# Weight halves kept in DRAM after the first chunk, and loaded as halves in the later chunks

## What was changed

In the first chunk every piece is loaded and split as before, and then the pair of halves (655 KB) is also stored to an internal DRAM tensor. In the later chunks there is no split: ACT and POOL skip it, and SyncE (SP) loads both halves of a piece with one DMA straight into its slot, once the product that last read the slot is done; TensorE waits for that DMA. The halves of a slot become one tile. The chunk loop becomes one chunk in line and a loop over three. GpSimd also gains one wait for the three parts of the spread queries, and counts on a semaphore that no engine waits for.

```diff
+        w_t = [sb(f"w{s}", [P, 2, PIECE], F32R) for s in range(SLOTS)]
+        w_hi_t = [t[:, 0, :] for t in w_t]
+        w_lo_t = [t[:, 1, :] for t in w_t]
...
+            def keep(slot, content):
+
+                sp.wait_ge(w_ok[slot], content + 1)
+                sp.dma_start(whole(halves, content + SLOT_BASE[slot]),
+                             f(w_t[slot][:, :, :]).rearrange("p h n -> p (h n)")).then_inc(kept[slot], 16)
+
+            def fetch(slot, content):
+
+                sp.dma_start(f(w_t[slot][:, :, :]).rearrange("p h n -> p (h n)"),
+                             whole(halves, content + SLOT_BASE[slot])).then_inc(w_here[slot], 16)
+
+            def used(use):
+                sp.wait_ge(ring_full[use[0]], use[1] + 1)
...
+                for i, piece in enumerate(order):
+                    load(*piece)
+                    if i >= RAWS:
+                        keep(*order[i - RAWS][2:4])
...
+            def next_head(c):
...
+                used(ring_use(c, "route", 1, 0))
+                fetch(8, 0)
+                after_base(9, 1)
...
+                after_base(10, 8)
...
+            def later_chunk(c):
+
+                def step(k, first=False):
+                    for slot, name in enumerate(("k", "v", "q0", "q1", "q2", "q3")):
+                        used(ring_use(c, "proj", name, k))
+                        fetch(slot, k + 1)
...
+                        for slot, name in ((10, "ho"), (6, "y0"), (7, "y1"), (8, "y2"), (9, "y3")):
+                            used(ring_use(c, "wo", name, k))
+                            fetch(slot, k + WO_FIRST[slot])
...
+            residual(0)
+            first_chunk()
+            for slot in range(SLOTS):
+                sp.wait_ge(kept[slot], CONTENTS[slot] * 16)
+            end(0)
+            with sp.Fori(1, CHUNKS) as c:
+                residual(c)
+                later_chunk(c)
+                end(c)
...
             def weights(c, s, content):
-                pe.wait_ge(w_ok[s], w_count(c, s, content))
+                if isinstance(c, int):
+                    pe.wait_ge(w_ok[s], content + 1)
+                else:
+                    pe.wait_ge(w_here[s], here_count(c, s, content))
...
             def split(c, part, j, slot, content, k=0):
 
+                if not isinstance(c, int):
+                    return
                 r, n = raw_use(c, part, j, k)
                 act.wait_ge(raw_full[r], (n + 1) * 16)
+                if not isinstance(content, int) or content > 0:
+                    act.wait_ge(kept[slot], content * 16)
                 copy(w_hi_t[slot][:, :], raw[r][:, :]).then_inc(w_hi_ok[slot], 1)
...
             def split(c, part, j, slot, content, k=0):
 
+                if not isinstance(c, int):
+                    return
                 r, n = raw_use(c, part, j, k)
-                pool.wait_ge(w_hi_ok[slot], w_count(c, slot, content))
+                pool.wait_ge(w_hi_ok[slot], content + 1)
                 lo(w_lo_t[slot][:, :], raw[r][:, :], w_hi_t[slot][:, :]).then_inc(w_ok[slot], 1)
...
                     last.then_inc(qx_ok, 1)
+                    pool.wait_ge(qx_ok, ((c * KC + hb) * 2 + q + 1) * 3)
+                    pool.sem_inc(p_past, 1)
```

More of the change, by code:

```diff
@@ L59 @@
 HEAD_ORDER = [8, 9, 0, 1, 10, 2, 3, 4, 5]
-LATE = 7
 STEP_ORDER = [0, 1, 2, 3, 4, 5, 10, 6, 7, 8, 9]
@@ L179, in then, with build @@
         self.eng.wait_ge(self.sem, self.base + self.n)
-def build(nc, xT, pos, idx, idx_tile, mask, bias, consts, stream, outT):
+def build(nc, xT, pos, idx, idx_tile, mask, bias, consts, stream, halves, outT):
     with ExitStack() as ctx:
@@ L188, in sem @@
             return ctx.enter_context(nc.semaphore(name))
-        w_hi_t = [sb(f"w_hi{s}", [P, PIECE], F32R) for s in range(SLOTS)]
-        w_lo_t = [sb(f"w_lo{s}", [P, PIECE], F32R) for s in range(SLOTS)]
+        w_t = [sb(f"w{s}", [P, 2, PIECE], F32R) for s in range(SLOTS)]
+        w_hi_t = [t[:, 0, :] for t in w_t]
+        w_lo_t = [t[:, 1, :] for t in w_t]
         raw = [sb(f"raw{r}", [P, PIECE]) for r in range(RAWS)]
@@ L249, in build @@
         w_ok = [sem(f"w_ok{s}") for s in range(SLOTS)]
+        kept = [sem(f"kept{s}") for s in range(SLOTS)]
+        w_here = [sem(f"w_here{s}") for s in range(SLOTS)]
         ld_const, ld_x, ld_pos, ld_idx = (sem(n) for n in ("ld_const", "ld_x", "ld_pos", "ld_idx"))
@@ L258, in build @@
         v_hi_ok, s_full, s_evac, smax, exp_ok = (sem(n) for n in ("v_hi_ok", "s_full", "s_evac", "smax", "exp_ok"))
+        p_past = sem("p_past")
         p_hi_ok, p_ok, pv_full, o_hi_ok, o_ok = (sem(n) for n in ("p_hi_ok", "p_ok", "pv_full", "o_hi_ok", "o_ok"))
@@ L268, in f, with here_count @@
             return ap.bitcast(F32)
-        def w_count(c, s, content):
-            return c * CONTENTS[s] + (content + 1)
+        def here_count(c, s, content):
+            return ((c - 1) * CONTENTS[s] + content + 1) * 16
         def step_of(c, k):
@@ L284, in _, with whole, load @@
         def _(sp):
-            def load(c, part, j, slot, content, k=0):
-                r, n = raw_use(c, part, j, k)
+            def whole(dram, at):
+                return dram[bass.ds(at, 1)].rearrange("o p n -> (o p) n")
+            def load(part, j, slot, content, k=0):
+                r, n = raw_use(0, part, j, k)
                 sp.wait_ge(raw_free[r], n + PRIMED)
[L288 to L293, removed]
+                sp.dma_start(raw[r][:, :], whole(stream, content + SLOT_BASE[slot])).then_inc(raw_full[r], 16)
+            def keep(slot, content):
[7 more added lines that the diff above has]
+                sp.wait_ge(ring_full[use[0]], use[1] + 1)
             sp.dma_start(cst[:, :], consts).then_inc(ld_const, 16)
@@ L311, in _, with first_chunk @@
             sp.dma_start(pos_i, chunk_of(pos, 0)).then_inc(ld_pos, 16)
-            load_head(0, "prologue")
-            with sp.Fori(0, CHUNKS) as c:
+            def first_chunk():
+                order = [("prologue", j, s, 0, 0) for j, s in enumerate(HEAD_ORDER)]
+                order += [("step", j, s, k + WO_FIRST[s] if s in WO_FIRST else k + 1, k)
+                          for k in range(KVH) for j, s in enumerate(STEP_ORDER)]
+                order += [("epi", j, s, KVH + WO_FIRST[s], 0) for j, s in enumerate(EPI_ORDER)]
+                order += [("b", s, s, hb + QKV2_FIRST + 1, hb) for hb in range(KC) for s in range(3)]
+                order += [("mid", j, s, content, 0) for j, (s, content) in enumerate(MID_PIECES)]
+                for i, piece in enumerate(order):
+                    load(*piece)
+                    if i >= RAWS:
+                        keep(*order[i - RAWS][2:4])
+                for piece in order[-RAWS:]:
+                    keep(*piece[2:4])
@@ new lines, in next_head, with after_base @@
+            def next_head(c):
+                def after_base(slot, n):
+                    sp.wait_ge(base_full, c * 8 + n)
+                    fetch(slot, 0)
+                used(ring_use(c, "route", 1, 0))
+                fetch(8, 0)
+                after_base(9, 1)
+                after_base(0, 3)
+                after_base(1, 4)
+                used(ring_use(c, "route", 1, 1))
+                fetch(2, 0)
+                sp.wait_ge(h_f_ok, c * 6 + 6)
+                sp.dma_start(pos_i, chunk_of(pos, c + 1)).then_inc(ld_pos, 16)
+                after_base(10, 8)
+                for slot, n in ((3, 5), (4, 6), (5, 7)):
+                    after_base(slot, n)
@@ new lines, in later_chunk @@
+            def later_chunk(c):
[3 more added lines that the diff above has]
+                        fetch(slot, k + 1)
+                    if first:
+                        used(ring_use(c, "lora", 2))
+                        fetch(10, 1)
+                        sp.wait_ge(base_full, c * 8 - 6)
+                        fetch(6, 0)
+                        used(ring_use(c - 1, "out2", 3))
+                        fetch(7, 0)
+                        for j in range(2):
+                            used(ring_use(c, "lora", j))
+                            fetch(8 + j, 1)
+                    else:
+                        for slot, name in ((10, "ho"), (6, "y0"), (7, "y1"), (8, "y2"), (9, "y3")):
+                            used(ring_use(c, "wo", name, k))
+                            fetch(slot, k + WO_FIRST[slot])
+                step(0, True)
+                with sp.Fori(1, KVH) as k:
+                    step(k)
+                for slot, name in ((10, "ho"), (6, "y0"), (7, "y1"), (8, "y2"), (9, "y3")):
+                    used(ring_use(c, "wo", name, KVH))
+                    fetch(slot, KVH + WO_FIRST[slot])
+                with sp.Fori(0, KC) as hb:
+                    for slot in range(3):
+                        used(ring_use(c, "b", slot, hb))
+                        fetch(slot, hb + QKV2_FIRST + 1)
+                used(ring_use(c, "wo", "y3", KVH))
+                fetch(10, 10)
+                for j in range(3):
```

(63 more changed lines are left out.)

## What the kernel has to compute

```python
x = x + attn(cond(x, mask, pos, idx, wq, wk, wv, wo, aq, bq, ...), w_q, w_k, w_v, w_o)
x = x + ffn(cond2(x, idx, W, Wr, A, B), W_base, b_base, W_router, A_stack, B_stack)
# every projection is a float32 product:
base = jnp.einsum('bti,io->bto', x, w)
return base + jnp.einsum('btr,bro->bto', jnp.einsum('bti,bir->btr', x, a[idx]), b[idx])
```

## Where the time went without the edit

| what | value |
|---|---|
| time, median of 3 | 2269.23 us |
| span of the profiled execution (its own time is not listed apart from it) | 2263.8 us |
| TensorE (PE) matmul busy | 1963.8 us, 87% |
| VectorE (DVE) busy | 1634.7 us, 72% |
| GpSimd (POOL) busy | 1356.9 us, 60%, of it low halves of weights 764.5 us |
| ScalarE (ACT) busy | 1040.4 us, 46%, of it high halves of weights 341.5 us (732 ns each) |
| DMA | 175.07 MB, 77 GB/s, queue q1 busy 25.7% of 16 engines |
| chain that ended last | DVE 41%, PE 22%, issue 17%, POOL 11%, ACT 6% |

### One profiled run, no edit

The page is one execution under the profiler, slowest core; times in us unless marked ns, Lnnn a source line. Parts: engine busy times, 40 slices in busy tenths (PEclk is TensorE's granted clock), DMA queues, the critical chain, the costliest instruction groups (busy, mean ns, idle before and its releaser), DMA issues.

```text
span 2263.8 us, 29294 instructions
## 1 busy us (share of the span) xinstructions
PE 1963.8 (87%) x8224; PEld 1560.0 (69%) x8224; DVE 1634.7 (72%) x2209; ACT 1040.4 (46%) x1692; POOL 1356.9 (60%) x933
## 2 busy tenths in 40 slices
PE   6899998887889999887888999987788899998877
PEld 5677776665667777665666777765566777776655
DVE  7777676785687777578578767748757777775874
ACT  3444344773344344476334434447533433444752
POOL 6666565763556656576356656666535665666654
PEclk9999999999999999999999999999999999999989
DMA  4322222112323223210232322321023222322103
GB/s 141 88 81 87 87 70 86 53 35 65 114 75 94 89 72 92 71 57 24 75 114 81 88 87 69 98 76 41 23 78 117 88 87 75 88 86 82 35 18 105
DMA packets 76545, 175.07 MB, mean 77 GB/s; under 512 B 9904, under 2 KB 10032, under 8 KB 75440
## 3 DMA queue, kind: packets, MB, share of 16 engines
q1 hardware_dynamic: 76464, 174.09, 25.7%
HBM read 169.86 MB, written 4.19 MB: 77 GB/s over the span
## 4 chain that ended last, share of the span: by engine, by line
DVE 41%; PE 22%; issue 17%; POOL 11%; ACT 6%; DVEq 1%; ACTq 1%; POOLq 0%; DMA 0%; SPq 0%
POOL w_lo L1203 7%; DVE r_cos L980 5%; PE att L350 5%; PE att L352 4%; PE att L351 4%; DVE r_sin L977 4%; DVE r_sin L976 4%; DVE p_lo L893 4%; DVE r_cos L975 4%; PE ring L350 3%; PE ring L351 3%; DVE sc L884 3%; PE ring L352 3%; DVE sc L862 2%; DVE y_acc L993 2%
## 5 line engine op out<-in xcount | busy, mean ns | idle before, releaser
L1203 POOL TENSOR_TENSOR w_lo<-raw,w_hi 128x640 fp32r<-128x640 f32 x479 | 764.5, 1596 | 407.5 <-ACT w_hi L599 323.6
L350 PE MATMUL ring<-act_hi,w_hi 128*128 128x512 f32 x1072 | 430.3, 401 | 70.6 <-DVE y_acc L993 49.7
L599 ACT ACTIVATE w_hi<-raw 128x640 fp32r<-128x640 f32 x479 | 341.5, 732 | 257.3 <-DMA raw<-in_stream 213.5
L351 PE MATMUL ring<-act_hi,w_lo 128*128 128x512 f32 x1072 | 421.2, 393 | 0.0
L352 PE MATMUL ring<-act_lo,w_hi 128*128 128x512 f32 x1072 | 420.5, 392 | 0.0
L350 PE MATMUL ring<-o_hi,w_hi 128*128 128x512 f32 x704 | 280.8, 399 | 32.1 <-DVE o_lo L1111 15.0
L350 PEld LDWEIGHTS ring<-act_hi,w_hi 128*128 128x128 f32 x1072 | 203.8, 190 | 141.4 <-issue 63.9
L352 PE MATMUL ring<-o_lo,w_hi 128*128 128x512 f32 x704 | 276.1, 392 | 0.0
L351 PE MATMUL ring<-o_hi,w_lo 128*128 128x512 f32 x704 | 276.0, 392 | 0.0
L1203 POOL TENSOR_TENSOR p_lo<-pT,p_hi 32x512 fp32r<-32x512 f32 x128 | 189.2, 1478 | 129.5 <-ACT p_hi L599 123.4
L862 DVE STREAM_TRANSPOSE sc<-att 32x512 f32<-32x512 f32 x128 | 92.0, 719 | 203.0 <-PE att L352 200.4
(11 more groups left out here) (142 smaller groups left out, 3624.9 us busy)
## 6 DMA issues: line engine op xcount, KB each, us to landing
raw<-in_stream SPq DMA_DIRECT2D x481, 320.0 KB, 2.9
x_res<-in_xT SPq DMA_DIRECT2D x4, 1024.0 KB, 7.4
out_T<-y_acc SPq DMA_DIRECT2D x4, 1024.0 KB, 5.9
r_cos<-in_xT SPq DMA_DIRECT2D x10, 256.0 KB, 4.0
r_sin<-in_xT SPq DMA_DIRECT2D x10, 256.0 KB, 4.8
sc<-in_idx SPq DMA_DIRECT2D x5, 256.0 KB, 5.6
pT<-in_pos SPq DMA_DIRECT2D x5, 256.0 KB, 2.8
cst<-in_consts SPq DMA_DIRECT2D x1, 94.5 KB, 1.9
```

Source lines behind the costliest of these rows:

```text
L350: nc.tensor.matmul(out, w[0], x[0], start=start, stop=False)
L351: nc.tensor.matmul(out, w[1], x[0], start=False, stop=False)
L599: return nc.scalar.activation(out, in_, ACT.Copy, scale=scale)
L1203: return nc.gpsimd.tensor_tensor(out, whole, f(hi), ALU.subtract)
```

## Forecast, written ahead of the run

TensorE was taken to set the pace in the steps. Gains of 7, 20 and 5 us make 32 us in each of three later chunks, 96 us; against 13 us more in the first chunk: 2186 us, range 2130 to 2240 us.

## Timing with the edit

Change in run time: -4.8%.

The kernel after took 2161.86 us (median of 4 runs, 2159.87 to 2164.07), the kernel before 2269.87 us beside it: a ratio of 0.9522, 95% interval 0.9509 to 0.9536. That is 4.8% faster; forecast were 2186 us in a range of 2130 to 2240 us. The profiled execution took 2164.07 us, with a span of 2162.0 us.

The account below looks back on a forecast made before the run.

Parts of the forecast that it names:

- TensorE sets the pace in the steps, one of its 2.7 idle us comes back, 7 us per chunk: Steps of later chunks: TensorE, busy 26.5 of 28.3 us, regains one of 2.7 us idle per 43 us step.
- 20 us per chunk from 905 to 1135 us (epilogue, second attention, routed layers): Later chunks: 11.5 us of GpSimd's low halves, 7 us of VectorE's excess and a few products make 20 us per chunk.
- the products that were forecast back at full clock: Second attention, at a clock of 0.94: a few products return to full clock, within the 20 us per chunk.
- VectorE's two-input operations are 1.79 us beside a busy GpSimd and 0.70 us beside an idle one, half of it on the path: From 905 to 1135 us: about half the excess of VectorE's subtractions and products on SBUF is on the path, 7 us.
- The head and the first step give 5 us: Head and first step of each later chunk: low halves come before other GpSimd work; 5 us gained per chunk.
- The first chunk costs 13 us for its stores: First chunk: 118 MB in 566 us keeps engines some 0.72 busy, loads arrive later, 13 us added.
- If stores and loads go one after another, the first chunk needs 220 us more: First chunk, rival: 3.7 us stores serial with 2.9 us loads, 785 us, kernel about 2390 us; chance of slower 0.10.
- Fetches stay hidden in later chunks: Later chunks: 11 x 655 KB per 43 us, DMA share 0.58; most fetches start a step ahead, so should stay hidden.

## Review

### Why the prediction was right in its sum and wrong in where the gain lies

**The main cause.** The weight splits on GpSimd read SBUF, and beside them VectorE's operations with two SBUF inputs took 1.33 us (the rotary sum, in the mean) and 1.78 us (the scaling of the probabilities) instead of 0.69 us. In the single instructions it is a wait and not a lower speed: in the steps of the kernel before, from 660 to 960 us, 32 such operations started with over 0.2 us of a GpSimd subtraction still to run, and each ended 0.55 us after that subtraction did. The 33 others started before the subtraction, at its very end or beside none, and took 0.68 to 0.69 us. Those operations lie on the chain of waits that set the period of a step over key heads. With the splits gone from the three later chunks, VectorE's work in a step fell from 32.3 to 28.3 us and the step from 43.0 to 40.0 us, where TensorE is busy throughout and alone on the chain. The kernel went from 2269.87 to 2161.86 us. Subtractions on GpSimd alone, on idle tiles, brought back 73.7 of the 108.0 us (2235.55 us); moved away from the key's low half they brought back 90 (2252.01 us); with ScalarE's copies and the old waits, nearly all (2264.68 us, step 42.9 us). Three memsets in each place, 1.90 us instead of 1.60 us of GpSimd's queue but no read, gave 2173.19 us and a step of 40.1 us. A part of the old chain was also GpSimd's queue (two splits and the key's low half, 4.4 of 43.0 us). It wasn't needed: with two subtractions per step moved away from there, no GpSimd instruction was on the chain and the step was 42.8 us.

The Trainium skill says in "SBUF — State Buffer", section "Who interferes with whom", that a VectorE instruction with two SBUF inputs contends with a GpSimd instruction that reads SBUF, and not with one that only writes it. The runs agree on both halves: VectorE's work per step was 32.1 us beside subtractions moved early, 29.2 us beside the longer memsets, 28.3 us beside neither; the 18 rotary sums that lay beside memsets alone took 0.69 us each.

**Total: right.** Forecast 2186 us, 3.7% faster; measured 2161.86 us, 4.8% faster, within the range. That it came so near is in part luck: per later chunk the steps gave 16.7 us more than forecast and the part behind them 12 us less, and the two errors nearly cancel.

**"TensorE sets the pace in the steps, one of its 2.7 idle us comes back, 7 us per chunk": wrong, and the step that failed.** Seven steps gave 23.7 us in the third chunk. TensorE's 26.5 busy of 28.3 us was read as a bound, but a busy share of 94% beside 6% of waits says that something else sets the period. The chain of one step shows it: of 43.0 us VectorE holds 23.4 and TensorE 6.5, just before the scores. By subtraction, VectorE's part would end the step at 43.0 - (32.3 - 28.3) = 39.0 us, so TensorE's 40.0 us ends it now. The 39.0 us is argued, not run; that TensorE ends it is shown, since from 700 to 790 us the chain of the kernel after holds nothing else.

**"20 us per chunk from 905 to 1135 us (epilogue, second attention, routed layers)": mis-sized, 8 us came.** GpSimd's low halves were 11.5 us of the chain of waits there, and were counted as a gain one for one. In the third chunk the last step and epilogue gave 0.6 us, the second attention 2.7 of 94.3 us, and the rest, routed layers included, 4.6 us. Other work of the same kind stays: GpSimd's own p_lo and q_lo read SBUF beside VectorE, so that VectorE's p_lo took 1.12 us before and 1.15 us after, and sc<-sc,s_max fell only from 1.10 to 0.98 us. The granted clock didn't rise either, 0.94 in both windows of 28.3 us, so the products that were forecast back at full clock aren't seen. The 2.7 us in the second attention needed both engines relieved: with the copies on ScalarE alone put back the second attention of the third chunk took 94.3 us (kernel 2176.11 us), with GpSimd's subtractions alone 94.5 us, as against 91.6 us with neither. Why no more came back was not tested.

**"VectorE's two-input operations are 1.79 us beside a busy GpSimd and 0.70 us beside an idle one, half of it on the path": the mechanism was right, its place was not.** It was applied to the second attention, where most of the stretch stays, and not to the steps, where it set the period.

**"The head and the first step give 5 us": right for the third and fourth chunks,** 5.2 and 6.1 us; the second gave 10.7 us, and no run shows why.

**"The first chunk costs 13 us for its stores": right.** It took 12.7 us longer. With one pair stored instead of 118, raw loads landed in 2.9 us again instead of 4.5, and the kernel took 2146.52 us, 15.3 us less.

**"If stores and loads go one after another, the first chunk needs 220 us more": no.** The first chunk took 586.7 us. Its 118 stores of 5.7 us and 118 loads of 4.5 us would be 1204 us one after another, so transfers overlapped; from 60 to 380 us the DMA engines moved 247 GB/s at a share of 0.68.

**"Fetches stay hidden in later chunks": right.** The loads of halves, 655 KB in 4.0 us, don't show among TensorE's waits from 560 to 1090 us, and in the steps it is busy without a gap.

### What to carry to other kernels

Before counting what a GpSimd operation costs, look at what it does to VectorE: compare the mean times of VectorE's operations with two SBUF inputs where GpSimd works and where it idles, then see whether they lie on the chain of one period of the loop. An engine that is 94% busy isn't the bound yet: take one period, follow its chain round, and ask which engine fills it. Where the interfering work can't be avoided, its form (whether it reads SBUF) and its place (whether it is running when VectorE's operation starts) count as much as its length.

### What the runs showed of the hardware that wasn't expected

- What a subtraction on GpSimd costs an operation of VectorE with two SBUF inputs is what was left of it when that operation started, less about 0.15 us: in the steps of the kernel before, 32 of 32 ended 0.545 to 0.552 us after it, and in the kernel after 9 of 9 ended 0.548 to 0.554 us after one of GpSimd's remaining ones. Where VectorE started first, it took 0.69 us.
- GpSimd's memsets, 3 x 0.63 us at each place, left the step of the loop at 40.1 us, where one subtraction of 1.60 us made it 41.8 us.
- The same number of subtractions cost 16.5 us more in total (2252.01 against 2235.55 us) when two per step were moved. In the steps the masking of the scores then took 1.55 us in the mean instead of 0.87 us, and the rotary sum 1.37 instead of 1.26 us, up to 2.04 us: the moved subtractions were now running when the masking started.
- A GpSimd subtraction of 128 x 640 took 1.30 us with one tile as both its inputs, and 1.60 us with two.
